# Layer 0's linear weights issued by GpSimd, the x tiles by SyncE, and the head's splits and products in the order of that

## What was changed

GpSimd issues the three block loads of layer 0's W_lin, directly behind the instruction that completes the identity and ahead of its other constants. SyncE issues the four x tiles of group 0 back to back and goes on with W_left and W_right. All three high halves of W_lin's blocks are made by ScalarE, the first of them ahead of the evictions of the first two transposed tiles, the other two behind the third tile's square root; before, VectorE made blocks 0 and 2 and ScalarE block 1. The low halves of blocks 0 and 2 are GpSimd's and that of block 1 VectorE's; before, block 0's was VectorE's and the other two GpSimd's. VectorE takes the third x tile's statistics ahead of the low halves of the first two transposed tiles. TensorE does both low-by-high products of block 0 ahead of block 1's, and transposes the third x tile ahead of block 1's products with the low half of the weight.

```diff
--- before.py
+++ after.py
@@ -262,16 +262,8 @@
                 sp.dma_start(adj_in[:, g], adj_g[g]).then_inc(adj_loaded[g], 16)
 
 
-            def load_lin0(c):
-                sp.dma_start(w_raw[:, 0, c], W_lin_turned[0][c * 128:(c + 1) * 128, :]).then_inc(lin0_loaded[c], 16)
-
-            load_x0(0)
-            load_x0(1)
-            load_lin0(0)
-            load_lin0(1)
-            load_x0(2)
-            load_lin0(2)
-            load_x0(3)
+            for b in range(GROUP):
+                load_x0(b)
             load_raw(1)
             load_raw(2)
             for b in range(GROUP):
@@ -422,15 +414,15 @@
                 wait_hT(0, HI, 1)
                 product(1, HI, HI, 0, start=True)
                 product(1, HI, LO, 0)
-                wait_hT(0, LO, 0)
-                product(0, LO, HI, 0)
+                for b in range(2):
+                    wait_hT(0, LO, b)
+                    product(b, LO, HI, 0)
                 pe.wait_ge(lin0_hi[1], 1)
-                product(0, HI, HI, 1)
-                product(1, HI, HI, 1)
-                product(0, LO, HI, 1)
-                wait_hT(0, LO, 1)
-                product(1, LO, HI, 0)
-                product(1, LO, HI, 1)
+                for b in range(2):
+                    product(b, HI, HI, 1)
+                for b in range(2):
+                    product(b, LO, HI, 1)
+                x_turn(0, 2)
                 pe.wait_ge(lin0_lo[1], 1)
                 for b in range(2):
                     product(b, HI, LO, 1)
@@ -439,7 +431,6 @@
                     product(b, HI, HI, 2)
                 for b in range(2):
                     product(b, LO, HI, 2)
-                x_turn(0, 2)
 
                 wait_hT(0, HI, 2)
                 for c in range(CH):
@@ -691,10 +682,12 @@
             touch_root()
             x_square_root(0, 0, 1)
             x_square_root(0, 1, 2)
+            first_linear_weight(0)
             x_turn(0, 0)
             x_turn(0, 1)
+            x_square_root(0, 2, 3)
             first_linear_weight(1)
-            x_square_root(0, 2, 3)
+            first_linear_weight(2)
             x_turn(0, 2)
             x_square_root(0, 3, 4)
             x_turn(0, 3)
@@ -821,10 +814,6 @@
                 dve.wait_ge(bias_moments, 1)
                 dve.tensor_scalar(own, own, bias_mv[:, 0:1], None, ALU.subtract).then_inc(bias_centred, 1)
 
-            def first_linear_high(c):
-                dve.wait_ge(lin0_loaded[c], 16)
-                dve.tensor_copy(w[HI][:, 0, LIN, c], w_raw[:, 0, c]).then_inc(lin0_hi[c], 1)
-
             def first_linear_weight(c):
                 dve.wait_ge(lin0_hi[c], 1)
                 dve.tensor_tensor(w[LO][:, 0, LIN, c], w_raw[:, 0, c], w[HI][:, 0, LIN, c].bitcast(f32),
@@ -1036,15 +1025,13 @@
             x_normalise(0)
             x_reciprocal(0, 1, 2, 2)
             x_normalise(1)
-            first_linear_high(0)
-            first_linear_weight(0)
+            x_statistics(0, 2)
+            x_moment(0, 2)
             x_turn(0, 0)
             x_turn(0, 1)
-            x_statistics(0, 2)
-            x_moment(0, 2)
-            first_linear_high(2)
             x_reciprocal(0, 2, 3, 3)
             x_normalise(2)
+            first_linear_weight(1)
             x_statistics(0, 3)
             x_moment(0, 3)
             x_reciprocal(0, 3, 4, 4)
@@ -1208,12 +1195,17 @@
 
         @block.gpsimd
         def _(pool):
+            def load_lin0(c):
+                pool.dma_start(w_raw[:, 0, c], W_lin_turned[0][c * 128:(c + 1) * 128, :]).then_inc(lin0_loaded[c], 16)
+
             def setup():
                 pool.memset(eps_col[:, :], EPS_IN).then_inc(eps_ready, 1)
                 pool.memset(ident[:, :], 0.0).then_inc(const_base, 1)
                 pool.wait_ge(const_base, 1)
                 pool.affine_select(out=ident[:, :], in_=ident[:, :], compare_op=ALU.not_equal, fill=1.0,
                                    base=0, pattern=[[-1, 128]], channel_multiplier=1).then_inc(const_ready, 1)
+                for c in range(CH):
+                    load_lin0(c)
                 pool.memset(h_lin[HI][:, :, H:HW].bitcast(f32), 0.0).then_inc(const_base, 1)
                 pool.memset(tri[:, :], 1.0).then_inc(const_base, 1)
                 pool.memset(lower[:, :], 1.0).then_inc(const_base, 1)
@@ -1259,7 +1251,7 @@
                                        ALU.add).then_inc(out_done_pool, 1)
 
             setup()
-            first_linear_weight(1)
+            first_linear_weight(0)
             pool.wait_ge(x_normed, 3)
             first_linear_weight(2)
             for t in range(LAST - 1):
```

## What the kernel has to compute

```python
h = jnp.maximum(_layernorm(x, axis=-1), 0.0)
for l in range(L):
    m_left = jnp.einsum('bsh,oh->bso', h, W_left[l])
    m_right = jnp.einsum('bsh,oh->bso', h, W_right[l])
    u_left = jnp.einsum('bih,bjh->bij', h, m_left) / temper
    u_right = jnp.einsum('bih,bjh->bij', h, m_right) / temper
    u = u_left * adj_tri + u_left * diag_mask + u_right * jnp.swapaxes(adj_tri, 1, 2)
    delta_exp_u = jnp.exp(u) * adj
    attention = delta_exp_u / (jnp.sum(delta_exp_u, axis=2, keepdims=True) + 1e-10)
    h_lin = jnp.einsum('bsh,oh->bso', h, W_lin[l]) + b_lin[l]
    ctx = jnp.matmul(attention, h_lin)
    h = jax.nn.relu(_layer_norm(ctx, ln_a[l], ln_b[l]))
out = x + h
```

## Where the time went without the edit

| | before |
|---|---|
| time, median of 3 runs | 123.63 us (123.63 to 136.62) |
| the profiled execution's own time | 123.7 us |
| its span, slowest core | 122.0 us (the cores: 121.5 to 122.0) |
| TensorE matmul, busy | 113.3 us, 93% of the span |
| VectorE | 93.7 us, 77% |
| ScalarE | 62.0 us, 51% |
| GpSimd | 10.6 us, 9% |
| granted TensorE clock, by core | 0.986 to 0.996 of full speed |
| DMA engines, share between 5.6 and 11.6 us | 0.99 |

### Its profile

One profiled execution on the slowest core, in us unless ns is written; L12 is line 12 of the kernel. 1 busy time (PEld: TensorE's weight loads), 2 busy tenths in 40 slices (PEclk: granted clock), 3 DMA queues, 4 the chain that ended last, 5 costly groups with the idle time before them and its releaser, 6 DMA issues.

```text
span 122.0 us, 1891 instructions; the slowest of 8 cores (121.5 to 122.0 us)
## 1 busy us (share of the span) xinstructions
PE 113.3 (93%) x676; PEld 103.3 (85%) x676; DVE 93.7 (77%) x224; ACT 62.0 (51%) x130; POOL 10.6 (9%) x29
## 2 busy tenths in 40 slices
PE   6978999999999999999999999999999999999900
PEld 6957988878988887999988888999999999999700
DVE  0876488989976669775899999645969989687890
ACT  4143548495938315747436557537566223732640
POOL 6033000000000030000000020000001200010070
PEclk9999999999999999999999999999999999999995
DMA  3899976988920000000000000000000030300023
GB/s 102 193 247 336 263 165 108 305 103 103 291 73 3 5 0 0 0 0 0 0 5 0 0 0 0 0 0 5 0 0 3 0 134 0 129 0 0 34 95 129
DMA packets 8328, 8.63 MB, mean 71 GB/s; under 512 B 1280, under 2 KB 8320, under 8 KB 8320
## 3 DMA queue, kind: packets, MB, share of 16 engines
q1 hardware_dynamic: 8032, 8.33, 26.7%
q10 hardware_dynamic: 288, 0.20, 0.5%
HBM read 6.95 MB, written 1.57 MB: 70 GB/s over the span
## 4 chain that ended last, share of the span: by engine, by line
PE 85%; DMA 4%; DVE 4%; ACT 2%; issue 1%; SPq 1%; POOL 1%
PE bank L364 41%; PE bank L406 16%; PE bank L463 13%; PE bank L522 6%; DMA w_raw<-_L_gnn_W_lin_turned_dram 4%; PE bank L414 4%; PE bank L331 2%; PE bank L314 2%; SPq L258 1%; ACT e_full L672 1%; DVE bank L1016 1%; DVE u_sum L922 0%; DVE em_full L929 0%; DVE w L830 0%; POOL c_root L1238 0%
## 5 line engine op out<-in xcount | busy, mean ns | idle before, releaser
L364 PE MATMUL bank<-hT,w 128*128 128x512 f32 (+1 forms) x270 | 53.4, 350 | 0.0
L364 PEld LDWEIGHTS bank<-hT,w 128*128 128x128 f32 x270 | 43.3, 188 | 6.4
L639 ACT ACTIVATE nT<-bank 128x512 fp32r<-128x512 f32 (+1 forms) x30 | 15.2, 510 | 16.2 <-PE bank L364 16.1
L406 PE MATMUL bank<-w,hT 128*128 128x384 f32 x117 | 22.4, 340 | 0.0
L879 DVE TENSOR_TENSOR nT<-bank,nT 128x512 fp32r<-128x512 f32 (+1 forms) x30 | 17.2, 578 | 4.8 <-ACT nT L639 4.3
L406 PEld LDWEIGHTS bank<-w,hT 128*128 128x128 f32 x117 | 19.9, 188 | 0.2 <-ACT hT L602 0.2
L463 PE MATMUL bank<-nT,hT 128*128 128x256 f32 x144 | 18.7, 284 | 0.0
L463 PEld LDWEIGHTS bank<-nT,hT 128*128 128x128 f32 x144 | 18.0, 191 | 0.1
L645 ACT ACTIVATE h_lin<-lin_full 128x384 fp32r<-128x384 f32 x15 | 7.7, 524 | 8.4 <-DVE lin_full L885 8.2
L522 PE MATMUL bank<-h_lin,expT 128*128 128x386 f32 (+1 forms) x48 | 10.2, 342 | 0.2 <-ACT h_lin L650 0.2
L885 DVE TENSOR_TENSOR lin_full<-bank,bias_row 128x384 f32<-128x384 f32 x15 | 8.2, 550 | 1.9 <-PE bank L406 1.9
(11 more groups left out here) (85 smaller groups left out, 121.3 us busy)
## 6 DMA issues: line engine op xcount, KB each, us to landing
x_in<-in_x_dram SPq DMA_DIRECT2D x8, 192.0 KB, 7.6
w_raw<-in_L_gnn_W_left_dram SPq DMA_DIRECT2D x2, 576.0 KB, 7.5
w_raw<-in_L_gnn_W_right_dram SPq DMA_DIRECT2D x2, 576.0 KB, 10.5
out_dram<-z SPq DMA_DIRECT2D x3, 384.0 KB, 2.8
w_raw<-_L_gnn_W_lin_turned_dram SPq DMA_DIRECT2D x3, 192.0 KB, 5.2
w_raw<-_L_gnn_W_lin_turned_dram SPq DMA_DIRECT2D x1, 576.0 KB, 14.1
adjT<-in_adj_turned_dram SPq DMA_DIRECT2D x2, 256.0 KB, 6.7
adj_in<-in_adj_dram SPq DMA_DIRECT2D x2, 256.0 KB, 9.6
```

What stands on the lines that cost most here:

```text
L364: mm = pe.matmul(project_bank(k, first, end), w[ws][:, layer, m, o, c * 128:(c + 1) * 128], hT[g][hs][:, o, first * S:end * S], start=(i = ...
L406: mm = pe.matmul(linear_bank(t, b)[:, 0:H], hT[g][hs][:, c, b * S:(b + 1) * S], w[ws][:, layer, LIN, c, :], start=(i == 0 and not own_bias ...
L639: act.activation(nT[HI][:, c, first:end, m, :], project_bank(k, first, end).rearrange("p (b i) -> p b i", i=S), ACT.Copy).then_inc(project ...
```

## Expected

TensorE, with next to no idle time from about 16 us, was taken as the bound. The head's products end 1.7 to 1.8 us sooner, about 0.55 us is given back: 123.63 - 1.2 = 122.4 us, range 121.3 to 124.0.

## Timing with the edit

Slower: a run takes 2.5% more time than it did.

The changed kernel takes 126.93 us (median of 5 runs, 126.57 to 127.13), the kernel before 123.63 us on the same chip: a ratio of 1.0251, with a 95% interval of 1.0222 to 1.0280. By the ratio it is slower by 3.1 us (0.0251 x 123.63), by the medians by 3.3 us.

The account below looks back on a forecast made before the run.

Parts of the forecast that it names:

- What bounds the kernel: TensorE, busy 9.80 of 9.80 us from 20.20 us; only the head, busy 4.71 of 6.00 us, can move.
- The first block near 5.2 us instead of 6.8: Head: W_lin's first block, issued by GpSimd at about 1.6 us, was to land 1.6 us sooner.
- The worth of an earlier first block: Head: the first product waits for that block, so its landing 1.6 us sooner helps end the head's products 1.7 to 1.8 us sooner.
- The low half on GpSimd, 0.45 us more: First block's low half moves from VectorE (0.56 us) to GpSimd (1.02 us), lengthening the path to the second product.
- The hole of 0.6 us ahead of the third tile's products closes: TensorE's idle time before the product at 11.63 us mostly closes, as the third x tile comes sooner.
- The strongest way to the other side: GpSimd's transfers slow, first block near 8 us, evictions behind it: 124.9 us; chance 0.04 for slower by over 2%.

## Afterwards

### Why the prediction was wrong

The kernel became slower by 3.1 us (ratio 1.0251; the medians are 126.93 and 123.63 us), where the prediction had 1.2 us less. **The main cause is that TensorE waits longer for its first linear products, for blocks that land later and for evictions that the new order puts behind them (0.9 to 2.1 us ahead of the first product, against at most 0.6 us before), and that its clock falls behind that wait.** Three terms, each the difference of two kernels' ratios to the kernel before, as parts of 123.8 us; by the intervals the first two are good to some half a microsecond:

- *The fallen clock, 1.4 us.* Before, the granted clock was 1.00 through the whole head on all cores. After, TensorE idles for 0.9 to 2.1 us before the first product, and on six of eight cores the clock drops to 0.50 (1.2 GHz) at 7.8 to 10.1 us, for up to 7 us. With six filler products in that idle time and nothing else changed, all cores stayed at 1.00 and the kernel took 125.61 us, ratio 1.0138 (1.0098 to 1.0179) instead of 1.0251 (1.0222 to 1.0280).
- *The late blocks, 1.0 us.* With the six filler products in both, the kernel with the new order took 124.42 us (ratio 1.0058) when SyncE issued the blocks and 125.61 us (1.0138) when GpSimd did. It is mostly the third block: with W_left and W_right held back until the blocks had landed, the third was there nearly 3 us sooner, and two cores at full clock started the first projection at 15.61 and 15.71 us instead of 16.62 and 16.78, though the first block came no sooner.
- *The order's own waits, 0.7 us*: the 1.0058 of the kernel with the new order, SyncE's old issues and the filler. ScalarE evicts the first transposed tiles only behind its copy of the first block, GpSimd makes its low half in 1.00 us, and VectorE's low halves of the turned tiles stand behind the third x tile.

The terms are not simply the one edit or the other. With the issues alone, in the old order, the kernel took 126.87 us at its lowest; six of its eight cores kept the full clock and started the first projection some 2.4 us late all the same, since VectorE stood still for the third block. With the order alone it took 126.12 us (ratio 1.0152), and by the ratios 1.2 of those 1.9 us were the clock.

Point by point:

- *What bounds the kernel.* It was said that TensorE has next to no idle time after 16 us and that what moves the head moves the end. That held, with the other sign: on core 0 the first projection came 3.4 us later and the span ended 3.3 us later.
- *The first block near 5.2 us instead of 6.8.* This is the step that failed first: the block was to land 1.6 us sooner and landed later, at 6.8 to 7.8 us on the eight cores against 5.2 to 6.8 us before. The 6.8 us was the latest of the eight. It was not issued sooner either (1.79 us from GpSimd, 1.71 us from SyncE). Being first in a queue of its own did not help: the x tiles and the large weight loads were issued beside it, W_left and W_right 1.4 us sooner than before, and all were served together. The prediction noted that the same bytes fill the DMA engines and used it only against the x tiles of the second group, not against the blocks. The Trainium skill (DMA: Bandwidth & Descriptors, "Issuing engines are not separate DMA queues") says that transfers issued by different engines run on the same 16 DMA engines and interleave, so that a second issuer saves little more than issuing time. The third block agrees: 11.3 to 12.3 us beside SyncE's loads, 8.5 to 9.5 us without W_left and W_right.
- *The worth of an earlier first block.* The sum took all 1.6 us of it as gained, but on five of the eight cores the block wasn't the last thing that the first product waited for. The kernel before, core 7 and then core 0:

```profile
7.25 3.47 PE L414 MATMUL bank<-w,hT 128*128 128x384 f32 x16 [0.59 <-DVE w L826]
```

```profile
7.39 3.17 PE L414 MATMUL bank<-w,hT 128*128 128x384 f32 x16 [0.23 <-ACT hT L602]
```

On core 7 the block landed at 6.81 us and on core 0 at 5.47 us, yet core 0 started its first product later: it waited for ScalarE's eviction of the first transposed tile, as cores 1, 4, 5 and 6 did. The idle time ahead of the first product was 0.03 to 0.59 us on the eight cores, and an earlier block can't give back more than that there.
- *The third block.* It wasn't in the sum. Its copy began at 8.9 to 9.3 us before and at 11.3 to 12.3 us after, and products of the first two tiles wait for it. It was issued at the same time in both (3.13 and 3.07 us). What changed is what stood ahead of it: W_left was issued 0.4 us before it, where it had been issued 0.95 us behind it.
- *The low half on GpSimd, 0.45 us more.* The operation took 1.00 us, as said. That ScalarE waits for the block ahead of the evictions was named, but not priced: with the block late it put the first product at 7.9 to 8.9 us, where it stood at 6.7 to 7.4; with SyncE's old issues, and so the block no later than before, the new order put it at 7.2 to 7.7.
- *The hole of 0.6 us ahead of the third tile's products closes.* It was expected to, as the third x tile would come sooner. Its statistics did begin sooner, at 6.2 to 7.7 us instead of 8.2 to 8.6, but its transpose stands behind the second block's products in TensorE's order and came at 10.40 to 12.57 us, not sooner than before (10.3 to 10.6). On the two cores at full clock a hole of 0.62 and 0.47 us now stands there for the third block.
- *The clock.* It wasn't mentioned. The Trainium skill (TensorE: Matmul & The Clock Gate, "HAM oscillation — how this bites in real kernels") describes that a wait for a transfer between groups of products can throttle the clock again, so that the next group starts cold. The traces agree in kind, 0.50 on six of eight cores behind waits of 0.9 to 2.1 us, but these waits are shorter than those of the page's example, and TensorE waited for an eviction that stood behind the transfer.
- *The strongest way to the other side* that was named, with a chance of 0.04 for slower by over 2%, was the right mechanism: a first block near 8 us with the evictions behind it, priced at 124.9 us. It lacked the third block and the clock, and came out 2.0 us too low.

What stays open: why the clock falls on one core and not on another (below). With the blocks issued by ScalarE as its first instructions the kernel took 126.71 us; in its one profiled execution, of 287.92 us, the third block landed at 8.2 to 9.1 us, being issued at 1.73 us and ahead of W_left, but the second x tile came 1.6 to 3.2 us later than in the changed kernel. Whether that is what cost the others their time is not shown.

### What to carry to other kernels

A transfer that is needed first has to be early in what the shared DMA engines are given; a queue of its own beside 1.2 MB of loads for later doesn't make it early, and taking it out of the common queue moves those loads ahead. Before an earlier landing is priced, read on every core what the first consumer waits for: the gain is at most that idle time. An idle time of TensorE of one or two microseconds must be priced at what the products behind it take at half clock, and a few filler products in it are a quick way to find that price: here they gave back 1.4 of 3.1 us. When a split is moved to an engine that also evicts, ask what that engine does while the split's input is still on its way.

### What was not expected of the hardware

- The clock's fall is not decided by the length of the wait alone. In one execution core 4 fell to 0.50 behind a wait of 1.01 us before the first product, while cores 2 and 6 kept 1.00 behind 1.11 and 1.50 us. The cores that fall change from execution to execution: in each of the five executions of the changed kernel one or two cores have a mean granted clock of 0.955 to 0.957, as core 0 had whose clock stood at 0.50 for 6.8 us, and one of them is the slowest.
- A wait cut in pieces is no safeguard: with the order alone, idle times of 0.41, 0.20 and 0.64 us between 7.2 and 9.6 us were enough on core 0, whose clock stood at 0.50 from 11 to 14 us. Core 2 of the same execution kept 1.00 behind 0.60, 0.20 and 0.99 us.
- In the old order of issue, the three blocks took 5.2 us (median) to land on SyncE's queue; on GpSimd's, with W_left and W_right issued 1.4 us sooner beside them, 6.5 us.
